# One VectorE instruction for the layernorm statistics of two chunks, and the variance made on GpSimd

### What is the reference?

```python
def _layernorm(x, axis=-1, eps=1e-05):
    m = jnp.mean(x, axis=axis, keepdims=True)
    v = jnp.var(x, axis=axis, keepdims=True)
    return (x - m) / jnp.sqrt(v + eps)
...
h = _layernorm(x, axis=-1) * (1 + ca) + sa
x = x + ga * _L0_attn_ref(h, ...)       # causal linear attention; ends in a layernorm
h = _layernorm(x, axis=-1) * (1 + cb) + sb
x = x + gb * _L0_ffn_ref(h, ...)        # two more layernorms: ahead of softmax attention, ahead of the experts
return x
```

### What does the change do?

`bn_stats` writes six numbers: for the elements at even places their count, their mean and their sum of squared deviations, and the same three for those at odd places. The change hands it two chunks interleaved, element by element (chunk c at the even places, chunk c + 1 at the odd ones), so that one instruction over 256 elements gives the mean and the sum of squared deviations of two chunks. `bn_aggr`, the addition of epsilon and a small memset leave VectorE. GpSimd gets one more instruction per set of statistics, which multiplies the sum by 1/D and adds epsilon, and it waits for the statistics themselves. The places of the calls stay as they are.

```diff
                 def c_rstd(b, m):
+                    pool.wait_ge(c_s_st[m], C // 2 * (b + 1))
+                    pool.tensor_scalar(c_ve[:, m, :], c_st[:, m, :, 2], 1.0 / D, LN_EPS, ALU.mult, ALU.add
+                                       ).then_inc(c_s_ve[m], 1)
+                    pool.tensor_scalar(c_nm[:, m, :], c_st[:, m, :, 1], -1.0, None, ALU.mult).then_inc(c_s_nm[m], 1)
                     pool.wait_ge(c_s_ve[m], b + 1)
-                    pool.tensor_scalar(c_nm[:, m, :], c_mv[:, m, :, 0], -1.0, None, ALU.mult).then_inc(c_s_nm[m], 1)
                     pool.tensor_tensor(c_rs[:, m, :], c_ve[:, m, :], k.halfneg[:], ALU.pow).then_inc(c_s_rs[m], 1)
...
-                def stats(src, b, st, mv, ve, s_st, s_mv, s_ve, s_nb):
-                    for c in range(C):
-                        dve.bn_stats(st[:, c, :], tile(src, b, c)).then_inc(s_st, 1)
-                    dve.wait_ge(s_st, C * (b + 1))
+                def two_stats(st, two):
+                    return dve.bn_stats(st.rearrange("p c s -> p (c s)"), two.rearrange("p c d -> p d c"))
+
+                def stats(tiles, st, b, s_st, s_nb):
                     wait(dve, s_nb, b)
-                    dve.memset(k.spare[:, 0:1], 0.0)
-                    for c in range(C):
-                        dve.bn_aggr(mv[:, c, :], st[:, c, :]).then_inc(s_mv, 1)
-                    dve.wait_ge(s_mv, C * (b + 1))
-                    dve.tensor_scalar(ve, mv[:, :, 1], LN_EPS, None, ALU.add).then_inc(s_ve, 1)
+                    for c in range(0, C, 2):
+                        two_stats(st[:, c:c + 2, :], tiles[:, c:c + 2, :]).then_inc(s_st, 1)
...
```

More of the change, by code:

```diff
@@ L283, in program @@
         a, b, c = carve(k.a_space), carve(k.b_space), carve(k.c_space)
-        a_st, a_mv, a_ve = a([C, 6]), a([C, 2]), a([C])
+        a_st, a_ve = a([C, 3]), a([C])
         a_rs, a_nb, a_nm = a([C]), a([C]), a([C])
@@ L306, in program @@
         c_parts = c([6, L], BF16)
-        c_st, c_mv = c([3, C, 6]), c([3, C, 2])
+        c_st = c([3, C, 3])
         c_ve, c_rs, c_nb, c_nm = c([3, C]), c([3, C]), c([3, C]), c([3, C])
@@ L317, in program @@
         nm, ve, rs = d([1]), d([1]), d([1])
-        st4, mv4 = d([2, C, 6]), d([2, C, 2])
+        st4 = d([2, C, 3])
         ve4, nm4, rs4, nb4 = d([2, C]), d([2, C]), d([2, C]), d([2, C])
@@ L338, in program @@
                                          sem_early("modulations_in"), sem_early("projection_in"))
-        a_s_st, a_s_mv, a_s_ve, a_s_rs = sem_early("a_stats"), sem_early("a_means"), sem_early("a_variances"), sem_early("a_rstd")
+        a_s_st, a_s_ve, a_s_rs = sem_early("a_stats"), sem_early("a_variances"), sem_early("a_rstd")
         a_s_nm = sem_early("a_mean_turned")
@@ L353, in program @@
         c_s_st = [sem_early(f"c_stats{m}") for m in range(3)]
-        c_s_mv = [sem_early(f"c_means{m}") for m in range(3)]
         c_s_ve = [sem_early(f"c_variances{m}") for m in range(3)]
@@ L404, in program @@
         d_s_pl, d_s_xn, d_s_xy = sem("d_pool_step"), sem("d_last_normed"), sem("d_rows_ready")
-        d_s_st, d_s_mv, d_s_ve = sem("d_end_stats"), sem("d_end_means"), sem("d_end_variances")
+        d_s_st, d_s_ve = sem("d_end_stats"), sem("d_end_variances")
         d_s_nm, d_s_rt, d_s_nb = sem("d_end_means_turned"), sem("d_end_rstd"), sem("d_end_shift")
@@ L633, in a_rstd @@
                 def a_rstd(a):
+                    pool.wait_ge(a_s_st, C // 2 * (a + 1))
+                    wait(pool, a_s_xn, a)
+                    pool.tensor_scalar(a_ve[:], a_st[:, :, 2], 1.0 / D, LN_EPS, ALU.mult, ALU.add).then_inc(a_s_ve, 1)
+                    pool.tensor_scalar(a_nm[:], a_st[:, :, 1], -1.0, None, ALU.mult).then_inc(a_s_nm, 1)
                     pool.wait_ge(a_s_ve, a + 1)
-                    wait(pool, a_s_xn, a)
-                    pool.tensor_scalar(a_nm[:], a_mv[:, :, 0], -1.0, None, ALU.mult).then_inc(a_s_nm, 1)
                     pool.tensor_tensor(a_rs[:], a_ve[:], k.halfneg[:], ALU.pow).then_inc(a_s_rs, 1)
@@ L859, in end_rstd @@
                 def end_rstd(i):
+                    pool.wait_ge(d_s_st, C // 2 * (i + 1))
+                    pool.tensor_scalar(ve4[:, i, :], st4[:, i, :, 2], 1.0 / D, LN_EPS, ALU.mult, ALU.add).then_inc(d_s_ve, 1)
+                    pool.tensor_scalar(nm4[:, i, :], st4[:, i, :, 1], -1.0, None, ALU.mult).then_inc(d_s_nm, 1)
                     pool.wait_ge(d_s_ve, i + 1)
-                    pool.tensor_scalar(nm4[:, i, :], mv4[:, i, :, 0], -1.0, None, ALU.mult).then_inc(d_s_nm, 1)
                     pool.tensor_tensor(rs4[:, i, :], ve4[:, i, :], k.halfneg[:], ALU.pow).then_inc(d_s_rt, 1)
@@ L1526, in a_stats @@
                     dve.wait_ge(w_s_x[min(a, 2)], 16 if a < 2 else 16 * 3)
-                    stats(k.x_all, a, a_st, a_mv, a_ve[:], a_s_st, a_s_mv, a_s_ve, a_s_nb)
+                    stats(k.tiles(of(k.x_all, a), C), a_st, a, a_s_st, a_s_nb)
                 def c_stats(b, m):
@@ L1535, in c_stats @@
                         dve.wait_ge(c_s_h, b + 1)
-                    stats((k.v_all, k.x_all, k.h_all)[m], b, c_st[:, m], c_mv[:, m], c_ve[:, m, :],
-                          c_s_st[m], c_s_mv[m], c_s_ve[m], c_s_nb[m])
+                    src = h_of(b) if m == 2 else k.tiles(of((k.v_all, k.x_all)[m], b), C)
+                    stats(src, c_st[:, m], b, c_s_st[m], c_s_nb[m])
                 def a_relu(a, z):
@@ L1831, in end_stats @@
                 def end_stats(i):
[L1832 to L1839, removed]
+                    for c in range(0, C, 2):
+                        dve.wait_ge(d_s_fh, LAST + c + 2 if i == 0 else END + 1)
+                        f = LAST + C * i + c
+                        two_stats(st4[:, i, c:c + 2, :], h[:, f:f + 2, 0:D]).then_inc(d_s_st, 1)
                 def end_logits(i, bank):
```

### What does the profiler show before the change?

One profiled execution on the slowest core, in us unless ns is written; L12 is line 12 of the kernel. 1 busy time (PEld: TensorE's weight loads), 2 busy tenths in 40 slices (PEclk: granted clock), 3 DMA queues, 4 the chain that ended last, 5 costly groups with the idle time before them and its releaser, 6 DMA issues.

```text
span 705.1 us, 16639 instructions
## 1 busy us (share of the span) xinstructions
PE 629.5 (89%) x5448; PEld 323.9 (46%) x5448; DVE 609.4 (86%) x1566; ACT 494.0 (70%) x1007; POOL 418.5 (59%) x931
## 2 busy tenths in 40 slices
PE   4599689889887798899999999999999999899994
PEld 2366566666555322222323323233333322498994
DVE  6878999998977898899999999999999995686552
ACT  3634656766645347888888888888898889855662
POOL 6212666575656457135676787887777872566553
PEclk9899999999999959999999999999999999999997
DMA  6664133243263313016430120302103001456600
GB/s 180 176 215 122 49 111 108 97 158 106 92 203 98 89 46 110 26 54 202 121 91 2 58 69 13 113 25 87 39 19 109 25 12 35 138 171 175 173 31 12
DMA packets 42900, 66.26 MB, mean 94 GB/s; under 512 B 7948, under 2 KB 36335, under 8 KB 39808
## 3 DMA queue, kind: packets, MB, share of 16 engines
q1 hardware_dynamic: 39232, 56.73, 26.8%
q0 software_dynamic: 3296, 8.41, 3.3%
q10 hardware_dynamic: 288, 0.07, 0.0%
HBM read 41.64 MB, written 22.26 MB: 91 GB/s over the span
## 4 chain that ended last, share of the span: by engine, by line
PE 51%; DVE 20%; ACT 17%; issue 6%; POOL 3%; DMA 1%; SPq 1%; ACTq 0%; POOLq 0%; DVEq 0%
PE bank L1081 11%; ACT arena L2000 10%; PE pair L1070 7%; DVE arena L1569 6%; PE bank L1042 6%; PE pair L1331 4%; DVE arena L1402 4%; PE pair L1340 2%; PE bank L1340 2%; DVE arena L1431 2%; PE bank L1092 2%; PE bank L936 2%; ACT arena L1969 2%; PE bank L925 2%; DVE arena L1552 1%
## 5 line engine op out<-in xcount | busy, mean ns | idle before, releaser
L2000 ACT ACTIVATE arena<-pair 128x512 f32<-128x512 f32 x506 | 278.1, 602 | 50.5 <-PE pair L1070 48.6
L1569 DVE TENSOR_REDUCE arena<-bank 128x1 f32<-128x512 f32 x388 | 251.3, 682 | 7.5 <-PE bank L1042 6.5
L1070 PE MATMUL pair<-q_stack,k_stack 64*128 64x512 bf16 x506 | 158.0, 386 | 5.9 <-ACT arena L2000 5.3
L1042 PE MATMUL bank<-k_stack,q_stack 63*128 63x512 bf16 x388 | 137.4, 395 | 8.6 <-DVE arena L1569 4.8
L1081 PE MATMUL bank<-arena,values 128*9 128x512 f32 x1024 | 134.7, 598 | 1.6 <-ACT arena L2000 1.5
L1402 DVE TENSOR_TENSOR arena<-bank,cst 128x512 f32<-128x512 f32 x128 | 82.1, 682 | 15.6 <-PE bank L910 15.1
L1569 DVE TENSOR_REDUCE arena<-pair 128x1 f32<-128x512 f32 x124 | 84.3, 680 | 1.5 <-PE pair L1042 1.1
L1042 PEld LDWEIGHTS bank<-k_stack,q_stack 63*128 63x128 bf16 x388 | 33.3, 93 | 109.6 <-DVE arena L1569 24.9
L715 POOL TENSOR_TENSOR arena<-arena 128x32 f32<-128x32 f32 (+6 forms) x312 | 68.8, 220 | 24.4
L1070 PEld LDWEIGHTS pair<-q_stack,k_stack 64*128 64x128 bf16 x506 | 40.6, 93 | 48.6 <-ACT arena L2000 26.4
L1914 ACT ACTIVATE arena<-bank,den_eps 128x512 f32<-128x512 f32 x32 | 21.7, 677 | 41.2 <-PE bank L936 41.2
(11 more groups left out here) (301 smaller groups left out, 1262.0 us busy)
## 6 DMA issues: line engine op xcount, KB each, us to landing
softmax_parts<-arena SPq DMA_DIRECT2D x8, 768.0 KB
q_stack<-softmax_parts SPq DMA_DIRECT2D x48, 128.0 KB, 2.9
k_stack<-softmax_parts SPq DMA_DIRECT2D x48, 128.0 KB, 3.0
linear_parts<-arena SPq DMA_DIRECT2D x7, 768.0 KB, 3.7
q_stack<-linear_parts SPq DMA_DIRECT2D x42, 128.0 KB, 2.9
k_stack<-linear_parts SPq DMA_DIRECT2D x42, 128.0 KB, 2.9
arena<-in_L_ffn_w_dram SPq DMA_DIRECT2D x16, 256.0 KB, 4.5
v_all<-token_rows SPq DMA_DIRECT2D x20, 192.5 KB, 2.7
```

The source lines that it names most:

```text
L1042: pe.matmul(bank[:], qs[b % 2][rows, slot, qt * P:(qt + 1) * P], ks[b % 2][rows, slot, :], start=True, stop=True).then_inc(d_s_m, 1)
L1070: pe.matmul(score_bank(s)[:], ks[u][rows, 2 * g + x, kt * P:(kt + 1) * P], qs[u][rows, 2 * g + x, :], start=True, stop=True).then_inc(d_s_ ...
L1569: dve.reduce_max(mx[:, m % 2, col:col + 1], bank[:], AX).then_inc(d_s_mr, 1)
L2000: act.activation(pt[:, kt % 2, x, half, :], score_bank(s)[:], ACT.Exp, scale=SCALE).then_inc(d_s_e, 1)
```

### How long did it take before?

| | |
|---|---|
| time, median of 3 runs | 722.83 us (722.69 to 724.22) |
| profiled execution's span | 705.1 us |
| busy share: TensorE / VectorE / ScalarE / GpSimd | 89% / 86% / 70% / 59% |
| busy in the stretch 110 to 150 us: TensorE / VectorE / ScalarE / GpSimd | 37.24 / 38.25 / 25.92 / 26.56 us |
| the same, 190 to 230 us | 31.13 / 30.74 / 20.96 / 25.09 us |
| the same, 300 to 640 us | 328.81 / 319.18 / 289.76 / 235.20 us |
| granted TensorE clock, 190 to 230 us and 230 to 265 us | 1.00 and 0.71 of full speed |

### What happened to the run time?

Run time went down by 1.6%.

The kernel takes 711.2 us (median of 4 runs, 710.37 to 712.72) where the kernel before took 723.05 us: the ratio is 0.9842, with an interval of 0.9824 to 0.9859, so 11.9 us or 1.6% less. The profiled execution of after has a span of 709.9 us beside a time of 712.0 us.

A forecast was written before the change was run, and what follows sets the result against it. It took the chain of waits through VectorE's statistics, with VectorE near its limit, as the bound. Savings of 12.6 us less 1.6 us for GpSimd gave -11.0 us, four fifths of it -8.8 us: 714.0 us, range 707.0 to 720.0.

The forecast's parts named there:

- The price of the interleaved instruction: VectorE's new bn_stats over 256 elements: estimated at 406 ns, or about 0.33 us each as instructions overlap.
- the rival of the forecast: Reading chunks 512 bytes apart costs VectorE a further 1.4 ns per element; time about 724.4 us; no separate chance given.
- The number of visits on the chain: Step loop and softmax start, 60 to 300 us: about 17 visits of bn_stats and 8 of GpSimd's power.
- the factor of four fifths: Discount on the whole gain, for TensorE or ScalarE ending the step just behind: -11.0 us becomes -8.8 us.
- The plain sum: Step loop and softmax start: 17 visits times -0.74 us plus 8 times +0.20 us on GpSimd, -11.0 us.
- sets off the chain that would loosen VectorE: Sets of statistics the chain does not visit also free VectorE time; no size of its own given.
- GpSimd's added instruction: The variance on GpSimd ahead of the power: about 0.20 us on each of 8 visits, 1.6 us added.
- The end statistics: Statistics said to lie behind TensorE's expert chain, so that changing them brings nothing.
- the softmax part stays as it is: Softmax part, like the experts, was said to stay unchanged; no gain or loss was put on it.

### Why the prediction came close, and where its terms missed

The forecast was 714.0 us; the measured time is 711.2 us, against 723.05 us before. The main cause of the gain is that one set of layernorm statistics holds VectorE 0.68 us instead of 1.39 us at places where TensorE, GpSimd and ScalarE wait for it: with every set read twice, which alone puts that time back (1.33 us), the kernel took 726.3 us, and all of the gain was gone. The outcome lies inside the range, but the forecast has the gain 3.1 us too small, and two of its terms missed in opposite directions.

- **The price of the interleaved instruction** was estimated as 0.33 us in a row, 406 ns alone, by the length of elementwise instructions of the kernel before. Measured: 0.34 us and 417 ns. That a stride of 512 bytes between neighbours would slow the reading, the rival of the forecast, did not come true. The Trainium skill, "SBUF — State Buffer", section "Door 1: The DMA port swizzle", says that every access that crosses to a new line of 16 bytes pays a penalty. Here each element lies on another line than the one ahead of it, and the 128 added elements cost 141 ns, about one a nanosecond, as in the elementwise instructions. The measurement decides: no such penalty shows in this instruction.
- **Why two long instructions beat four short ones**: the four old `bn_stats` started 195 ns apart (four in 0.78 us), the new ones 340 ns apart for twice the elements. The Trainium skill, "VectorE: DVE Perf Modes", section "The TRN2 errata", gives 58 cycles a fixed part and one cycle per element at 0.96 GHz; an estimate from that page is 194 and 327 ns, and the trace agrees within 5% from start to start, while the single durations, 276 and 417 ns, are 82 and 90 ns longer. The larger part of the saving is the four aggregations, the memset and the addition, which went altogether.
- **The number of visits on the chain** held. The forecast counted 17 visits of `bn_stats` and 8 of GpSimd's power out of the shares; the pieces of that profile's own chain show 18 and 8, and a second, typical profile of the kernel before shows 18 and 10. Worked out again with that second profile, 10 visits of the step loop with the power at -0.45 us and 5 without at up to -0.71 us make up to -8.1 us, and the loop's end moved by -7.9 us (-6.6 us beside the first profile). That these come so close is in part luck: after the change the loop's chain passes `bn_stats` only 10 times, and a visit that leaves the chain may give less than its full price, while TensorE's granted clock, with a mean of 0.96 before and 1.00 after from 60 to 225 us, may account for up to some 2 us, an estimate from the two profiles of before.
- **The step that missed in size is the factor of four fifths**, put on for waits that would take part of the gain back, with no row behind it. The plain sum was -11.0 us, the factor made it -8.8, and -11.9 was measured (-10.5 between the profiles of the two kernels). That the plain sum lies so near is in part luck too, as its price for GpSimd was 1.4 us too low (below). Nothing of size was taken back: up to the last exponential the gain is 11.1 us, and the expert part is as long as before (93.7 and 94.5 us).
- **The step that missed in kind**: the factor was also argued with sets off the chain that would loosen VectorE. With the eight sets of the first layernorm read twice, which the chain does not visit, the changed kernel took 712.4 us, within the noise of 711.2, and the end of the step loop moved by 0.3 us. VectorE was busy 38.34 of 40 us in the stretch from 110 to 150 us and is busy 34.39 us after the change, and this run shows the price of such sets with that slack alone; for the fuller VectorE of the kernel before it stays open.
- **GpSimd's added instruction** was put at 0.20 us on 8 visits, 1.6 us. It adds 0.27 us and the chain now passes the power 11 times: 3.0 us. Without it the step loop was 3.6 us shorter, and the kernel by its ratios 2.7 us faster, though the intervals touch. With the variance made on VectorE instead, the step loop ended 1.0 us earlier, and yet the kernel took 713.3 us; why is open.
- **The end statistics**, said to lie off the chain, do so as far as can be told: with them as before the kernel took 713.3 us, with an interval that overlaps that of 711.2 us; a part of up to some 3.5 us is not ruled out.
- The forecast's statement that **the softmax part stays as it is** was wrong by its own sum, which counted visits there (three, 240 to 280 us). From the first row maximum to the first exponential it takes 21.0 us instead of 22.7 us; two sets stand there, and twice 0.71 is 1.4 us. The part as a whole is 3.2 us shorter, but other kernels with the same statistics took up to 370.5 us for it against 370.1 and 371.1 us in the two profiles of before, so more than about 1.7 us is not shown.

Why the added instruction is dearer than its length: in places GpSimd has become the next in line. GpSimd's timeline of after shows two sets of one step (start, length, then idle time and what ended it):

```profile
192.36 0.20 POOL L650 TENSOR_SCALAR arena<-arena 128x4 f32<-128x4 f32 x1 [1.57 <-DVE arena L1436]
192.63 0.23 POOL L652 TENSOR_SCALAR arena<-arena 128x4 f32<-128x4 f32 x1
192.83 1.04 POOL L654 TENSOR_TENSOR arena<-arena,halfneg 128x4 f32<-128x4 f32 x1
194.01 0.20 POOL L657 TENSOR_TENSOR arena<-arena 128x4 f32<-128x4 f32 x1
194.16 1.16 POOL L680 TENSOR_TENSOR arena<-arena 128x512 bf16<-128x512 f32 x1
195.41 0.20 POOL L650 TENSOR_SCALAR arena<-arena 128x4 f32<-128x4 f32 x1
```

The second set starts at 195.41 with no idle time ahead of it: it waits for GpSimd's own work, the first set and a subtraction of 1.16 us (L680), and not for VectorE. Along such a stretch the 0.27 us is paid twice in one step. The chain of waits of after shows two such stretches up to its softmax part (192 and 215 us).

### What carries over to other kernels?

Count the visits of the chain of waits to the work that is shortened, take the saving per visit from start to start, subtract what is added on the path behind it, and do not discount the sum without a row that shows what will take it back. Work that the chain did not visit cost almost nothing here when it was doubled (0.3 us of the step loop for eight sets), though VectorE was busy 86% of the stretch from 110 to 150 us. Compare a profile's span with the timed runs before its rows are trusted for a late stage: 705.1 us beside 723 us was a sign that one stage was not the usual one.

### What did the runs show of the hardware?

The same expert part takes 81.5 us in one execution of the kernel before and 94.5 us in another. In the slower one, as in after, TensorE stands still twice (2.6 and 5.3 us there, 3.3 and 5.4 us in after) and its granted clock then falls from 2.4 to 1.2 GHz for a while: it is 0.50 from 635 to 640 us there and from 625 to 630 us in after. The stretches of 10 us of the first profile of before, of the second, and of after (length; busy us and instructions of TensorE, its weight loads, VectorE, ScalarE and GpSimd; granted clock; DMA share and GB/s):

```profile
636.00:646.00 10.00, 8.60 (x73) 8.07 (x72) 6.42 (x27) 5.09 (x9) 7.67 (x8) 1.00 0.55 161
```

```profile
626.00:636.00 10.00, 6.98 (x53) 6.53 (x52) 3.20 (x15) 3.10 (x6) 5.84 (x6) 0.86 0.54 177
636.00:646.00 10.00, 10.00 (x59) 9.84 (x58) 6.13 (x31) 3.04 (x5) 5.21 (x6) 0.62 0.24 85
```

```profile
616.00:626.00 10.00, 6.11 (x44) 5.66 (x43) 3.54 (x16) 2.90 (x5) 5.26 (x6) 0.84 0.50 163
626.00:636.00 10.00, 10.00 (x62) 10.00 (x61) 5.42 (x27) 2.45 (x4) 5.69 (x6) 0.65 0.24 87
```

At the lower clock TensorE is busy throughout and gets through 59 or 62 matmuls in 10 us, against 92 in a later stretch of the first profile of before (1.00). What makes it stand still was not tried and stays open. The change is not needed for it, since the unchanged kernel shows it too.
